# One block for both layers, early weights and early token ranking in a two-layer kernel

### Which function is being tuned?

```python
def _L1_ffn(x, ...):   # as the kernel does it: top 1 of E = 4, I = 512
    ...
def _mamba2(x, in_w, conv_w, ...):            # once forward, once on the reversed sequence
    zxbcdt = x @ in_w.T
    ...
    xBC = silu(_dconv(xBC, conv_w, conv_b))   # 4 taps
    y = _ssd(dt, A, xh, Bm, Cm) + Dp * xh     # recurrence over time
    y = y.reshape(...) * silu(z)
    y = y * rsqrt(mean(y * y) + EPS) * norm_w
    return y @ out_w.T
```

### What was edited?

- The two blocks become one. The first layer's streams are now functions (`first_sync`, `first_tensor`, ...), and each engine, instead of meeting the others, waits in `first_left` for the counters of the first layer's last steps.
- The second layer's mixer weights are put into the memory of `wqkv`, loaded when the first layer has read that for the last time; their two products (taps, `outw`) are made by GpSimd at the end of the first layer.
- The tokens are ranked in two parts: tiles 0 to 11 (`NEARLY`) at the end of the first layer, tiles 12 to 15 in the second. So that a place is known before all are counted, each expert has a region of 2,048 rows in a new tensor `xs1_sorted`, which is filled with zeros at the start; a table tells where each tile's rows are, and another shifts the places for the way back.
- Expert sets are taken in steps 0, 2, ..., 8.
- The gathers are spread over steps 12 to 15, two tiles (four DMAs) in each.

```diff
-SCATTERS = 4
-GATHER_AT = 13
+NEARLY = (G - 1) * GT
+ROWS = B * T
+GATHER_AT = 12
+GATHERS = 2
 def eh_at(u):
-    return [u // 2 - 1] if u % 2 == 0 and 0 <= u // 2 - 1 < NQ1 else []
+    return [(u - 0) // 2] if u % 2 == 0 and 0 <= (u - 0) // 2 < NQ1 else []
 def gathers_at(u):
-    return OUT_TILES[3 * (u - GATHER_AT):3 * (u - GATHER_AT) + 3] if u >= GATHER_AT else []
+    return OUT_TILES[GATHERS * (u - GATHER_AT):GATHERS * (u - GATHER_AT + 1)] if u >= GATHER_AT else []
...
# end of first_sync (SyncE); its start also fills xs1_d with zeros
+                full0(sp, "qk", G - 1, 2 * NP - 1)
+                full0(sp, "v", G - 1, GT - 1, 1)
+                sp.dma_start(inw[:, :, :], a["inw"]).then_inc(mamba_loaded, 16)
...
# end of first_tensor (TensorE)
                 attn_end(G - 1)
+                o = open0(pe, "early")
+                pe.wait_ge(oh_ready, 1)
+                picks = oh[:, 0:NEARLY, :].rearrange("p n e -> p (n e)")
+                pe.matmul(o[:, 0:E1 * NEARLY], causal[:, :], picks, start=True, stop=True)
+                filled0(pe.matmul(o[:, 64:64 + E1 * NEARLY], ones[:, :], picks, start=True, stop=True), "early")
                 x2_jobs(G - 1)
                 dt_job(G - 1)
...
# end of first_gpsimd (GpSimd)
                 root(var2_ready, rstd2_ready, G, slice((G - 1) * GT, G * GT))
+                pool.wait_ge(taps_loaded, 32)
+                for d in range(2):
+                    m = pool.tensor_tensor(wtap[:, d, :, :], wtap[:, d, :, :],
+                                           bcw[:, d, :].unsqueeze(1).broadcast_to([P, TAP, P]), ALU.mult)
+                m.then_inc(taps_ready, 1)
...
+                m.then_inc(outw_ready, 1)      # after four products outw * normw
+                pool.wait_ge(zero1_filled, 16)
+                pool.wait_ge(pos1_ready, 1)
+                for n in range(NEARLY):
+                    pool.indirect_dma_start(xs1_d, bass.IndirectOffsetOnAxis(ap=pos1_i[:, n:n + 1], axis=0),
+                                            xn2_all[:, n // NT, n % NT, :], None).then_inc(scattered1, 16)
...
# end of first_vector (VectorE)
+                rank_tokens(dve, then, 0, NEARLY, part3(0), part3(256), by_token(0)).then_inc(oh_ready, 1)
                 result(G - 1)
                 norm2(G - 1)
+                full0(dve, "early")
+                place_tokens(dve, then, 0, NEARLY, psum0("early"), keep_early, by_expert(64), cum_early[:, :, :], by_token(128),
+                             region[:, :], lambda m: taken0(m, "early"), lambda: done0(dve, "early")).then_inc(pos1_ready, 1)
                 dt_copies(G - 1)
+            def first_left(eng):
+                full0(eng, "dt", G - 1)
+                done0(eng, "x2r", G - 1)
+                done0(eng, "dt", G - 1)
+                eng.wait_ge(outw_ready, 1)
...
# second layer, SyncE
-                    sp.dma_start(inw[:, :, :], a["inw"]).then_inc(mamba_loaded, 16)
...
+                    first_sync(sp)
+                    first_left(sp)
...
                     def load_rows(q):
-                        sp.dma_start(xr[:, q % 2, 0:n, :], xs_d[GT * q * P:(GT * q + n) * P, :]...
+                        for t in range(set_size(q)):
+                            row = sp.value_load(row1_i[0:1, GT * q + t:GT * q + t + 1], min_val=0, max_val=E1 * ROWS - P)
+                            sp.dma_start(xr[:, q % 2, t, :], xs1_d[bass.ds(row, P), :]).then_inc(xr_loaded[q % 2], 16)
...
-                    sp.wait_ge(etile1_ready, 1)
-                    for j in range(WS1):
-                        load_w1(j, expert_of(j))
+                    sp.wait_ge(etile1_ready, 2)
                     sp.wait_ge(scattered1, 16 * NTT)
                     load_rows(0)
+                    for j in range(WS1):
+                        load_w1(j, expert_of(j))
                     load_rows(1)
...
# second layer, GpSimd
-                    pool.wait_ge(pos1_ready, 1)
-                    for n in range(SCATTERS):
+                    pool.wait_ge(pos1_ready, 2)
+                    for n in range(NEARLY, NTT):
                         scatter(n)
                     pool.wait_ge(decays_ready, 1)
                     scale_x(0)
                     pool.wait_ge(skip_ready, 1)
                     skip_x(0)
-                    for n in range(SCATTERS, 2 * SCATTERS):
-                        scatter(n)
...
-                        for n in scatters_at(u):
-                            scatter(n)
...
# second layer, VectorE
                     conv(0)
-                    places1()       # places, tile table and scatter places of all 16 tiles, 16 operations
+                    places1()       # place_tokens for tiles 12 to 15
+                    tile_table()    # 21 small operations: experts and rows of the tiles, places for the way back
                     dve.wait_ge(ident4_ready, 1)
                     scans(0)
-                    ...             # outw * normw
                     weights(0)
```

More of the change, by code:

```diff
@@ L371, in awaiting_once, with rank_tokens, place_tokens @@
             return await_full, await_done, opened, psum, filled, taken
+        def rank_tokens(dve, then, n0, n1, rgt, req, rrank):
+            n = n1 - n0
+            lg = dtf_all[:, :, :, MH:2 * MH].rearrange("p b n e -> p (b n) e")[:, n0:n1, :]
+            lj = lg.unsqueeze(2).broadcast_to([P, n, E1, E1])
+            le = lg.unsqueeze(3).broadcast_to([P, n, E1, E1])
+            dve.tensor_tensor(rgt, lj, le, ALU.is_gt)
+            then(dve.tensor_tensor(req, lj, le, ALU.is_equal))
+            then(dve.tensor_tensor(req, req, before[:, 0:E1, 0:E1].unsqueeze(1).broadcast_to([P, n, E1, E1]), ALU.mult))
+            then(dve.tensor_tensor(rgt, rgt, req, ALU.add))
+            then(dve.tensor_reduce(rrank, rgt, AX.X, ALU.add))
+            return dve.tensor_scalar(oh[:, n0:n1, :], rrank, 1.0, None, ALU.is_lt)
+        def place_tokens(dve, then, n0, n1, o, keep, tot, cum, place, first, taken, await_taken):
+            n = n1 - n0
+            among = o[:, 0:E1 * n].rearrange("p (n e) -> p n e", e=E1)
+            total = o[:, 64:64 + E1 * n].rearrange("p (n e) -> p n e", e=E1)
+            flat = lambda t: t.rearrange("p e n -> p (e n)")
+            then(dve.tensor_copy(tot, total.rearrange("p n e -> p e n")))
+            then(dve.tensor_tensor_scan(flat(cum), flat(keep[:, :, :]), flat(tot), 0.0, ALU.mult, ALU.add))
+            then(dve.tensor_tensor(place, among, cum.rearrange("p e n -> p n e"), ALU.add))
+            taken(dve.tensor_tensor(place, place, total, ALU.subtract))
+            await_taken()
+            then(dve.tensor_tensor(place, place, first.unsqueeze(1).broadcast_to([P, n, E1]), ALU.add))
+            then(dve.tensor_tensor(place, place, oh[:, n0:n1, :], ALU.mult))
+            then(dve.tensor_reduce(pos1[:, n0:n1], place, AX.X, ALU.add))
+            return dve.tensor_copy(pos1_i[:, n0:n1], pos1[:, n0:n1])
         with nc.Block() as block:
@@ new lines, in attn_part, with attn_end @@
+                def attn_part(g, p):
+                    o = psum0("attn", g) if p else open0(pe, "attn", g)
+                    done0(pe, "oT", g, p)
+                    if p == 0:
+                        pe.wait_ge(wout_loaded, 16)
+                    for k in range(GT):
+                        pe.matmul(o[:, k * P:(k + 1) * P], oT[:, p, k * P:(k + 1) * P], wout[:, p, :],
+                                  start=(k + p == 0), stop=True, skip_group_check=True)
+                def attn_end(g):
+                    o = psum0("attn", g)
+                    done0(pe, "oT", g, NP - 1)
+                    for k in range(GT):
+                        m = pe.matmul(o[:, k * P:(k + 1) * P], oT[:, NP - 1, k * P:(k + 1) * P], wout[:, NP - 1, :],
+                                      start=False, stop=True, skip_group_check=True)
+                    filled0(m, "attn", g)
@@ new lines, in xs_job, with eh_job @@
+                def xs_job(q):
+                    o = open0(pe, "xs", q)
+                    pe.wait_ge(xs_loaded[q % 2], 16 * (q // 2 + 1))
+                    for k in range(min(GT, NX - GT * q)):
+                        m = pe.transpose(o[:, k * P:(k + 1) * P], xs_rows[q % 2][:, k, :], ident[:, :])
+                    filled0(m, "xs", q)
+                def eh_job(t):
+                    j, n = expert_tile(t), token_tile(t)
+                    if j is None:
+                        pe.wait_ge(ffn_loaded, 64)
+                        w, x = ws1, xT[:, n // GT, n % GT * P:(n % GT + 1) * P]
+                    else:
+                        pe.wait_ge(we_loaded[j % WS], 16 * (j // WS + 1))
+                        if j % GT == 0:
+                            done0(pe, "xs", j // GT)
+                        w, x = we[:, j % WS, 0:512], xsT[j // GT % 2][:, j % GT * P:(j % GT + 1) * P]
+                    o = open0(pe, "eh", t)
+                    for i in range(HT):
```

(270 more changed lines are left out.)

1238 lines of the change are left out of this document (483 added, 755 removed).

### Where does the old version spend its time?

The page is one execution under the profiler, slowest core; times in us unless marked ns, Lnnn a source line. Parts: engine busy times, 40 slices in busy tenths (PEclk is TensorE's granted clock), DMA queues, the critical chain, the costliest instruction groups (busy, mean ns, idle before and its releaser), DMA issues. The chain is left out here.

```text
span 699.4 us, 15788 instructions
## 1 busy us (share of the span) xinstructions
PE 620.6 (89%) x6016; PEld 503.7 (72%) x6016; DVE 424.7 (61%) x1131; ACT 329.8 (47%) x794; POOL 275.8 (39%) x294
## 2 busy tenths in 40 slices
PE   4997999999999999999999998459499999999934
PEld 2546996489998469999549897347378778788824
DVE  5379850863331574441388855388548787789943
ACT  3563235644444754443764322244276696583500
POOL 3001387301110001111263742128737557757784
PEclk9999999999999999999999999668889999999976
DMA  7400321116664006661010100032130320100022
GB/s 260 132 1 2 117 105 48 55 43 184 202 191 142 1 7 204 201 200 54 15 50 13 32 21 2 28 108 82 36 88 16 93 76 13 47 16 14 12 56 55
DMA packets 40603, 52.84 MB, mean 76 GB/s; under 512 B 5584, under 2 KB 30160, under 8 KB 40528
## 3 DMA queue, kind: packets, MB, share of 16 engines
q1 hardware_dynamic: 37456, 45.53, 21.7%
q0 software_dynamic: 3072, 6.30, 2.9%
HBM read 41.26 MB, written 10.55 MB: 74 GB/s over the span
## 5 line engine op out<-in xcount | busy, mean ns | idle before, releaser
L967 POOL TENSOR_TENSOR og_g<-o_g,gate 128x512 f32<-128x512 f32 x32 | 41.1, 1284 | 258.1 <-DVE o_g L1128 145.2
L834 ACT ACTIVATE hT<-bank,we 128x128 f32<-128x128 f32 x156 | 45.1, 386 | 77.5 <-PE bank L709 77.5
L600 PE MATMUL bank<-xT,wqkv 128*128 128x512 f32 x128 | 62.7, 613 | 0.0
L1233 DVE TENSOR_SCALAR ebuf<-ebuf 128x512 f32<-128x512 f32 x64 | 28.5, 445 | 53.4 <-ACT ebuf L894 53.4
L1143 DVE TENSOR_TENSOR obuf<-bank,we 128x128 f32<-128x128 f32 x39 | 11.2, 287 | 72.3 <-PE bank L719 72.3
L1097 DVE TENSOR_TENSOR sm<-bank,causal 128x512 f32<-128x512 f32 x64 | 41.1, 683 | 17.5 <-PE bank L618 17.5
L894 ACT ACTIVATE ebuf<-bank 128x512 f32<-128x512 f32 x64 | 38.0, 598 | 26.1 <-PE bank L600 20.7
L926 POOL DMA_INDIRECT xn<-eo_sorted,posi x32 | 31.8, 995 | 31.1 <-DMA eo_sorted<-obuf 22.2
L719 PE MATMUL bank<-we,hT 128*128 128x128 f32 x312 | 43.3, 282 | 0.0
L709 PE MATMUL bank<-xTr_all,we 128*128 128x128 f32 x312 | 41.2, 275 | 0.0
L600 PEld LDWEIGHTS bank<-xT,wqkv 128*128 128x128 f32 x128 | 23.4, 194 | 23.3 <-issue 22.6
(11 more groups left out here) (286 smaller groups left out, 1547.5 us busy)
## 6 DMA issues: line engine op xcount, KB each, us to landing
we<-in_we SPq DMA_DIRECT2D x39, 578.0 KB, 3.9
w<-in_we SPq DMA_DIRECT2D x19, 258.0 KB, 3.2
xs_sorted<-zero_t SPq DMA_DIRECT2D x1, 2496.0 KB, 12.1
eo_sorted<-obuf SPq DMA_DIRECT2D x39, 64.0 KB, 3.7
xTr_all<-xs_sorted SPq DMA_DIRECT2D x9, 256.0 KB, 3.8
wqkv<-in_w_qkv SPq DMA_DIRECT2D x2, 768.0 KB, 7.5
x_all<-in_x SPq DMA_DIRECT2D x4, 256.0 KB, 3.8
xr<-xs_sorted SPq DMA_DIRECT2D x4, 256.0 KB, 2.8
```

What stands on the lines that cost most here:

```text
L600: filled0(pe.matmul(o[:, :], wqkv[:, c:c + P], xT[:, g, :], start=True, stop=True), "qk", g, j)
L834: m = act.activation(hT[:, t % 2, i, :], psum0("eh", t)[:, i * P:(i + 1) * P], ACT.Gelu, bias=bias[:, i:i + 1])
L967: pool.tensor_tensor(og_g[:, :, :], o_g[:, :, :], gate[:, :, p * P:(p + 1) * P], ALU.mult).then_inc(og_ready, 1)
```

### How long did it take before?

| | |
|---|---|
| median of 3 runs | 700.98 us (700.78 to 702.66) |
| profiled execution | 701.24 us, span 699.4 us |
| TensorE busy, span | 620.6 us, 89% |
| VectorE busy | 424.7 us, 61% |
| ScalarE busy | 329.8 us, 47% |
| GpSimd busy | 275.8 us, 39% |
| mean granted TensorE clock | 0.953 of full speed |

### What did the forecast say?

Bounds: waits at the layer change, then TensorE in expert steps, finally GpSimd's row gathers. Step 13 starts 10 to 11 us earlier, steps 13 and 14 take 25 instead of 25.8, the tail stays: about 11 us less, 690 us (682 to 698).

### Faster or slower?

The kernel now needs 2.6% less time.

The changed kernel takes 683.24 us (median of 4 runs, 682.92 to 684.64) against 701.62 us before on the same chip (700.78 to 702.66): a ratio of 0.974, with a 95% interval of 0.971 to 0.976, or 18.4 us less. The profiled execution, the longest of the four with 684.64 us, spans 682.8 us, 16.6 us less than the span before; the rest of this part divides these 16.6 us.

The account below looks back on a forecast made before the run.

Parts of the forecast that it names:

- The wait of 9.6 us for sorted rows goes: Step 2: TensorE's 9.6 us wait goes, with rows wanted in step 0 and 12 of 16 scatters issued before the layers meet.
- The weights' wait of 7.7 us cannot count in full; the first y product comes 4 us earlier: Second layer's start: weights land during the first layer, but the first y product moves only 4 us, from 476.85 to 473.
- GpSimd's 16 scatters ahead of its first scaling: Hand-over: all 16 scatters, about 1.3 us each, precede GpSimd's first input scaling, where 4 stood, limiting the first y product's gain.
- VectorE shares the stretch with GpSimd's tap multiplies: Hand-over: VectorE gains a longer table of tiles and shares this stretch with GpSimd's tap multiplies; no size given.
- Ten steps with experts at 13.5 us each: Steps 0 to 9, with expert work, take 13.5 us each, as from step 3 to 13 before, ending about 606.
- Its old start of step 13, 651: Step 13 was taken to start at 651 before and near 641 after the change: 10 to 11 us gained.
- The expert tiles start two steps earlier, and late steps without experts are shorter: Expert work falls in steps 0 to 9; steps 10 and 11, without experts, take 11 us each.
- Step 12 at 12.5 us, steps 13 and 14 at 25 us with four gathers each instead of 25.8 with six: Late steps: step 12 with four gathers takes 12.5 us; steps 13 and 14 together take 25 us instead of 25.8.
- The slower ending: Scatters hold the first y product at 477, step 0 waits for rows, late steps stay 13 us: about 704 us; slower 0.09.

### Why the prediction came out right, and what it had wrong

The time measured, 683.24 us, lies in the range given (682 to 698), near its fast end, and the direction was right. The centre, 690, forecast 11 us of gain; 18.4 came. The cause that was named first, the wait for sorted rows, is the right one; several terms of the sum were mis-sized, and two errors partly cancelled.

The main cause is that 12 of GpSimd's 16 scatters are issued at the end of its first-layer stream and the other four right behind them, where 12 stood behind the first scaling and in steps 0 and 1 of the second layer. The rows are sorted at 471.9 us instead of 505.6. Two kernels that differ in the place of the scatters alone took 684.44 and 700.93 us: 16.5 us. The second has all of the early loading and the single block and is no faster than the kernel before (ratio 0.999, 0.997 to 1.001). With the early scatters and the ranking that they need, but the weights loaded late and the expert sets and gathers as before, the kernel took 685.89 us.

Point by point, as the prediction had it:

- **The wait of 9.6 us for sorted rows goes.** Right, and it is the core: 0.5 us are left. But only the wait was named. Before the change, step 2 took 24.65 us from its y product to the next one: the wait, and 15.1 us of TensorE at a mean granted clock of 0.79. With the same work in step 2 and the scatters early it took 12.5 us, at 1.00. Between the y products of steps 0 and 13 TensorE was idle for 16.1 us before the change and for 6.7 after it.
- **The weights' wait of 7.7 us cannot count in full; the first y product comes 4 us earlier.** It came 2.6 us earlier, and the estimate for the weights themselves was good: from the end of the first layer (VectorE's dt copies) to the first y product it is 20.8 us instead of 25.3, which is 4.5 less, and with the weights loaded late again it is 25.3. The reason given for it was GpSimd's 16 scatters ahead of its first scaling; the trace shows another: the scaled inputs were ready 2.5 us before the y product, and TensorE waited 1.8 us for VectorE's scans, which stand behind the longer table of tiles. The 2.1 us by which the 4.5 came out smaller lie ahead of the dt copies: the prediction named that VectorE shares the stretch with GpSimd's tap multiplies, but set no price. VectorE's last normalisation of the first layer took 3.23 us instead of 1.11, and 1.12 us when GpSimd's multiplies were moved away.
- **Ten steps with experts at 13.5 us each.** This is the term that failed most. It was measured from a y product (519.33, step 3) to a yg (654.41, step 13), and a yg comes some 7 us into its step. From y product to y product the same ten steps took (647.35 - 519.33) / 10 = 12.8 us. Ten such steps from 473 end at 601, and the y product of step 10 came at 600.89 (from a start 1.2 us later); ten of 13.5 us end at 608, for which the prediction wrote 606. Its old start of step 13, 651, is too late as well (647.35), and this hid about half of the error. With equal marks its own sum would have given some 12.7 us of gain instead of 11.
- **The expert tiles start two steps earlier, and late steps without experts are shorter.** The late steps are (about 11 us), but the early steps are longer by the same work. With the gathers put back, moving the expert sets back to steps 2 to 10 made the kernel not slower but some 4 us faster (684.44 against 688.76). From the y product of step 0 to that of step 13, which is the same work, the traces have 157.05 us with the sets from step 2 and 159.68 with the sets from step 0; with late weights too it is 156.7 against 159.9. Why the early start costs 3 us there was not settled.
- **Step 12 at 12.5 us, steps 13 and 14 at 25 us with four gathers each instead of 25.8 with six.** Mis-sized: step 12 took 10.3 us, and from the yg of step 13 to that of step 15 it was 21.2 us (642.05 to 663.22), 4.6 less than before. One gather holds GpSimd for about 1.25 us with its issue, so four fewer in these two steps are 5.0 us; the prediction had the price of a scatter at hand and did not use it, but put a floor of 12.5 us under a step without a row to rest it on. The yg of step 13 comes 1.3 us later behind its y product than before, so of the 4.6 us 3.3 are left from the y product of step 13 on. With six gathers in a step put back alone, that stretch was 32.9 us again, against 29.6, and the time 5.5 us longer by the medians.
- **The slower ending: the scatters hold the first y product at 477 and step 0 inherits the wait for rows.** It did not come. The first y product was at 474.21 and step 0 waited 0.5 us for its rows.

By equal marks the span's gain is 2.6 us up to the first y product, 11.1 between the y products of steps 0 and 13, and 3.3 at the gathers, less 0.4 behind them: 16.6 us.

The Trainium skill, in "SBUF — State Buffer", section "SBUF: two separate sides", says that VectorE in a two-port mode (or with two inputs from SBUF, against a GpSimd instruction that reads there) and GpSimd use one shared pair of ports, and that whichever instruction starts first holds the pair to its end while the other is blocked. The trace agrees in size: the first two of the normalisation's operations took about 1.29 us each beside two GpSimd multiplies of 1.25 us each, and 0.34 us each where GpSimd was still. No run shows in which mode these operations ran.

### What carries over to other kernels?

When one engine feeds a stage with many small DMAs of its own issue, ask first when the last of them is issued: the wait that another engine shows is only part of what its place costs. Measure steps between equal marks, the same operation in each step, before multiplying by a number of steps. A wait seen on the busiest engine is worth what the other engines leave of it: here the 7.7 us of wait for weights were worth 4.5, and GpSimd's products, which moved forward with the loads, cost 2.1 of these. An experiment that undoes one part of a change may undo a cost with it, so look for a mark between the two.

### What did the runs show of the hardware?

The 12.8 us for which TensorE stood idle cost twice. Right behind them, from 509.7 to 513.4 us, the granted clock was 0.50 (1.2 GHz), and from 516 us on it was 1.00 (2.4 GHz) again. A transposing group of four matmuls took 1.1 us at the low clock, and 32 expert matmuls, during which it rose, 4.88 us on the chain; in the kernel that differs in the place of the scatters alone, and has no such wait, they took 0.44 and 3.77 us.

Four VectorE operations that take 0.34 us each when GpSimd is still (1.12 us in all, as they overlap) took 3.23 us in all beside GpSimd's multiplies. Beside GpSimd's indirect DMAs another kind of VectorE operation kept its time: two scans into `Lm` took 2.33 to 2.34 us, with scatters beside them and without.
